# DLRM tower: Wl in five K chunks, the last relayout through DRAM scratch, and twenty idle matmuls in the tail

### Which function is being tuned?

```python
e = stack([tbl_n[ids[:, n]] for n in range(26)], axis=1)     # gathers
x = layer_norm(dense @ Wd.T, gd, bd)                         # 128
y = layer_norm(einsum('bnd,ed->bne', e, Ws), gs, bs)
y = layer_norm(einsum('bne,pn->bep', y, Wsi), gsi, bsi)      # 32 features p
T = concatenate([x[:, None, :], swapaxes(y, 1, 2)], axis=1)  # 33 x 128
Z = einsum('bnd,bmd->bnm', T, T)
out = layer_norm(Z[:, TRIL_I, TRIL_J] @ Wl.T, gl, bl)        # 528 -> 512, 384 are used
h = concatenate([out[:, :384], dense], axis=1)
h = maximum(h @ W_top1 + b_top1, 0)                          # 512
h = maximum(h @ W_top2 + b_top2, 0)                          # 256
return h @ W_top3
```

### What was edited?

- The 32 x 32 pairs are cut in blocks of 4 columns instead of 8, which leaves 576 rows instead of 640, in four and a half chunks. The rows for x and for the constants, which had a sixth chunk, move into the free half of the fifth; one of the 32 features is left out there, since their sum is zero, and its weights are folded into the others. Wl has 5 chunks (`ZQ`), 15 matmuls a tile instead of 18, and a relayout reads 9 pieces instead of 7.
- The 16th tile's relayout goes through the scratch: SP and POOL write two quarters each, then SP, POOL and ACT read the nine pieces.
- The end of tile 14's product moves from the step 0 after the last tile to step 7 of the last tile, and its statistics, norm, transposes (now to `p_emb`) and gain move forward with it. ACT's `h2_relu` of tile 13 moves behind the last square root.
- 12 matmuls whose result nobody reads stand before the last Z matmuls, and 8 before the transposes of the last tile.

```diff
-PAIR_Q = 8
+PAIR_Q = 4
 PAIR_CHUNKS = 5
-PAIR_PARTS = [(0, 16, 0, 0, 0), (16, 16, 0, 1, 0), (8, 16, 8, 2, 0), (24, 8, 8, 3, 0), (24, 8, 24, 3, 64),
-              (16, 16, 16, 4, 0)]
-ZQ = PAIR_CHUNKS + 1
-PAIR_PARTS.append((0, PROJ, PROJ, PAIR_CHUNKS, 0))
+PAIR_PARTS = [(0, 32, 0, 0, 0), (4, 28, 4, 1, 0), (28, 4, 28, 1, 112), (8, 24, 8, 2, 0), (24, 8, 24, 2, 96),
+              (12, 20, 12, 3, 0), (20, 12, 20, 3, 80), (16, 16, 16, 4, 0)]
+ZQ = PAIR_CHUNKS
+KEPT = PROJ - 1
+X_ROW = CONST_ROW + 2
+PAIR_PARTS.append((0, KEPT, PROJ, ZQ - 1, X_ROW))
 ZS_PARTS = [(0, 3), (3, ZQ)]
-WL_STEPS = {0: (0, 1), 1: (2, 3), 2: (4, 5)}
+WL_STEPS = {0: (0, 1), 1: (2, 3), 2: (4,)}
+LAST_READS = {"sp": (0, 2, 4, 7), "pool": (1, 5, 8), "act": (3, 6)}
+IDLE = {"stats": 8, "z": 12}
...
-        def last_move(queue, moves, name):
-            for (p0, n_p, q0, cc, row), j in moves:
-                n_q = PAIR_Q if cc < PAIR_CHUNKS else 2
-                queue.dma_start(zs[LAST % 2][row:row + n_p * n_q, cc, 32 * j:32 * j + 32],
-                                zt[LAST % 2][32 * j + p0:32 * j + p0 + n_p, q0:q0 + n_q, :]
-                                ).then_inc(last_z_in[name][cc], 16)
+        def pair_read(queue, b, i):
+            p0, n_p, q0, cc, row = PAIR_PARTS[i]
+            n_q = PAIR_Q if i < len(PAIR_PARTS) - 1 else 2
+            return queue.dma_start(zs[b][row:row + n_p * n_q, cc, :], scratch[b][p0:p0 + n_p, q0:q0 + n_q, :])
+        def last_reads(queue, name):
+            queue.wait_ge(last_z_out_sp, 32)
+            queue.wait_ge(last_z_out_pool, 32)
+            for i in LAST_READS[name]:
+                pair_read(queue, LAST % 2, i).then_inc(last_z_in[name][PAIR_PARTS[i][3]], 16)
+        def pair_write(queue, b, j):
+            return queue.dma_start(scratch[b][:, :, 32 * j:32 * j + 32], zt[b][32 * j:32 * j + 32, :, :])
...
# SP, after the tiles (POOL does the same with j = 2, 3)
             sp.wait_ge(zt_ready, TILES * CHUNKS)
-            last_move(sp, LAST_ON["sp"], "sp")
+            for j in (0, 1):
+                pair_write(sp, LAST % 2, j).then_inc(last_z_out_sp, 16)
+            last_reads(sp, "sp")
...
# PE, before_z
-                if k == 0 and exists(t - 2):
+                if k == 0 and exists(t - 2) and exists(t):
                     wl_matmul(t - 2, 2)
                 if k in (6, 7) and earlier(t - 1):
                     wl_matmul(t - 1, k - 6)
+                if k == 7 and is_last(t):
+                    wl_matmul(t - 1, 2)
...
# PE, step
+                if k == 1 and is_last(t - 1):
+                    idle_matmuls(p_out, IDLE["z"])
                 if k == 1 and exists(t - 3):
                     top3_matmul(t - 3)
                 if is_chunk(s - 2):
                     z_matmul(s - 2, k)
                 if not exists(t):
                     before_z(it, b, k)
+                if k == 0 and is_last(t - 1):
+                    top2_matmul(t - 3, 1)
+                    pe.wait_ge(zn_ready, LAST)
+                    for kc in range(ZK):
+                        last = nc.tensor.transpose(p_emb[:, kc * P:(kc + 1) * P], zn[:, kc * P:(kc + 1) * P],
+                                                   ident_sb[:])
+                    last.then_inc(z_tp, 1)
...
+            def idle_matmuls(bank_free, n):
+                for _ in range(n):
+                    nc.tensor.matmul(bank_free[:, 0:P], ident_sb[:], w2_sb[:, 0, 0:P], start=True, stop=True)
# PE, last_tile
                 top3_matmul(LAST - 1)
+                idle_matmuls(p_emb, IDLE["stats"])
...
# ACT, step
                 if k == 1 and is_last(t - 1):
-                    y_copy(t - 3)
+                    h2_relu(t - 3)
                 if is_chunk(s - 2):
                     z_copy(it, b, k)
                 if k == 1 and is_last(t - 1):
-                    act.wait_ge(zt_ready, TILES * CHUNKS)
-                    last_move(act, LAST_ON["act"], "act")
-                if k == 0 and exists(t - 3):
+                    y_copy(t - 3)
+                    last_reads(act, "act")
+                if k == 0 and exists(t - 3) and exists(t):
                     h2_relu(t - 3)
...
# DVE, step
+                if k == 7 and is_last(t):
+                    out_statistics(t - 1)
+                if k == 0 and is_last(t - 1):
+                    out_norm(t - 2)
-                if k == 2 and is_last(t - 1):
+                if k == 1 and is_last(t - 1):
                     dve.wait_ge(z_tp, LAST)
```

More of the change, by code:

```diff
@@ L36 @@
 ZCOLS = PROJ + 2
-EXTRA = 66
 CONST_ROW = 64
@@ L42 @@
 LAST_PAIR = TILES // 2 - 1
-PAIR_Q = 8
+PAIR_Q = 4
 PAIR_CHUNKS = 5
-PAIR_PARTS = [(0, 16, 0, 0, 0), (16, 16, 0, 1, 0), (8, 16, 8, 2, 0), (24, 8, 8, 3, 0), (24, 8, 24, 3, 64),
-              (16, 16, 16, 4, 0)]
-ZQ = PAIR_CHUNKS + 1
-PAIR_PARTS.append((0, PROJ, PROJ, PAIR_CHUNKS, 0))
+PAIR_PARTS = [(0, 32, 0, 0, 0), (4, 28, 4, 1, 0), (28, 4, 28, 1, 112), (8, 24, 8, 2, 0), (24, 8, 24, 2, 96),
[4 more added lines that the diff above has]
+PAIR_PARTS.append((0, KEPT, PROJ, ZQ - 1, X_ROW))
 ZS_PARTS = [(0, 3), (3, ZQ)]
 ZS_READS = [sum(lo <= cc < hi for _, _, _, cc, _ in PAIR_PARTS) for lo, hi in ZS_PARTS]
-WL_STEPS = {0: (0, 1), 1: (2, 3), 2: (4, 5)}
[L57 to L61, removed]
+WL_STEPS = {0: (0, 1), 1: (2, 3), 2: (4,)}
+LAST_READS = {"sp": (0, 2, 4, 7), "pool": (1, 5, 8), "act": (3, 6)}
+LAST_COUNT = {name: [16 * sum(PAIR_PARTS[i][3] == cc for i in reads) for cc in range(ZQ)]
+              for name, reads in LAST_READS.items()}
 LAST = TILES - 1
+IDLE = {"stats": 8, "z": 12}
 TOP1_PAIRS = [(mo, kc) for mo in range(TOP1 // P) for kc in range(ZK + DK)]
@@ L122, in dlrm_tower @@
         wlx_raw = sb("wlx_raw", [PROJ, MAXD])
-        wl_extra = sb("wl_extra", [EXTRA, MAXD])
+        wl_extra = sb("wl_extra", [P, MAXD])
         gain_p = sb("gain_p", [P, PAIR_CHUNKS])
@@ L129, in dlrm_tower @@
         sum_pq = sb("sum_pq", [P, PAIR_CHUNKS])
-        fold_z = sb("fold_z", [P, PAIR_CHUNKS, EXTRA])
-        fold_x = sb("fold_x", [PROJ, EXTRA])
+        fold_s = sb("fold_s", [P, PAIR_CHUNKS, PROJ])
+        fold_z = sb("fold_z", [P, PAIR_CHUNKS, P])
+        fold_gx = sb("fold_gx", [PROJ, PROJ])
+        fold_x = sb("fold_x", [PROJ, P])
         w1_sb = sb("w1_sb", [P, ZK + DK, TOP1])
@@ L163, in dlrm_tower @@
         xn = sb("xn_sb", [P, E])
-        x_sums = sb("x_sums", [EXTRA, P])
+        x_sums = sb("x_sums", [X_ROW, P])
         x_t = [sb(f"x_t{b}", [P, P]) for b in range(2)]
@@ L225, in dlrm_tower @@
         z_out = [sem(f"z_out{b}") for b in range(2)]
-        last_z_in = {name: [sem(f"last_z_{name}{cc}") for cc in range(ZQ)] for name in LAST_ON}
+        last_z_out_sp = sem("last_z_out_sp")
+        last_z_out_pool = sem("last_z_out_pool")
+        last_z_in = {name: [sem(f"last_z_{name}{cc}") for cc in range(ZQ)] for name in LAST_READS}
         last_hi_ready = sem("last_hi_ready")
@@ L353, in tile @@
                     for j in range(QUAD):
-                        sp.dma_start(scratch[1 - b][:, :, 32 * j:32 * j + 32], zt[1 - b][32 * j:32 * j + 32, :, :]
-                                     ).then_inc(z_out[1 - b], 16)
+                        pair_write(sp, 1 - b, j).then_inc(z_out[1 - b], 16)
                     sp.wait_ge(z_out[1 - b], (it + b) * (16 * QUAD))
-                    for p0, n_p, q0, cc, row in PAIR_PARTS:
-                        n_q = PAIR_Q if cc < PAIR_CHUNKS else 2
+                    for i, (_, _, _, cc, _) in enumerate(PAIR_PARTS):
                         part = 0 if cc < ZS_PARTS[0][1] else 1
-                        sp.dma_start(zs[1 - b][row:row + n_p * n_q, cc, :],
-                                     scratch[1 - b][p0:p0 + n_p, q0:q0 + n_q, :]).then_inc(zs_in[1 - b][part], 16)
+                        pair_read(sp, 1 - b, i).then_inc(zs_in[1 - b][part], 16)
             for t in range(TILES + 1):
@@ L365, in _ @@
             sp.wait_ge(zt_ready, TILES * CHUNKS)
-            last_move(sp, LAST_ON["sp"], "sp")
+            for part in range(2):
+                sp.wait_ge(zs_in[LAST % 2][part], (TILES // 2 - 1) * (16 * ZS_READS[part]))
+            for j in (0, 1):
+                pair_write(sp, LAST % 2, j).then_inc(last_z_out_sp, 16)
+            last_reads(sp, "sp")
             sp.wait_ge(y_ready, TILES)
@@ L386, in _ @@
             pool.wait_ge(zt_ready, TILES * CHUNKS)
-            last_move(pool, LAST_ON["pool"], "pool")
+            for part in range(2):
+                pool.wait_ge(zs_in[LAST % 2][part], (TILES // 2 - 1) * (16 * ZS_READS[part]))
+            for j in (2, 3):
+                pair_write(pool, LAST % 2, j).then_inc(last_z_out_pool, 16)
+            last_reads(pool, "pool")
         @block.tensor
@@ L420, in fold_matmul @@
                 for cc in range(2 * k, min(2 * k + 2, PAIR_CHUNKS)):
-                    nc.tensor.matmul(p_out[0:EXTRA, :], fold_z[:, cc, :], wl_raw[:, cc, :], start=cc == 0, stop=False)
```

(81 more changed lines are left out.)

### What did one profiled run look like?

One profiled execution on the slowest core, in us unless ns is written; L12 is line 12 of the kernel. 1 busy time (PEld: TensorE's weight loads), 2 busy tenths in 40 slices (PEclk: granted clock), 3 DMA queues, 4 the chain that ended last, 5 costly groups with the idle time before them and its releaser, 6 DMA issues.

```text
span 581.8 us, 19617 instructions
## 1 busy us (share of the span) xinstructions
PE 527.6 (91%) x7518; PEld 455.8 (78%) x7518; DVE 425.4 (73%) x1108; ACT 438.6 (75%) x1879; POOL 404.3 (69%) x432
## 2 busy tenths in 40 slices
PE   1679789999999999999999999999999999999987
PEld 0565677888788887888888788888888798888875
DVE  4487878777687877877787878777787777778632
ACT  1397788878787888878788887878788887878631
POOL 5777777777777777777777777777777777772040
PEclk9999989999999999999999999999999999999998
DMA  6311414233141423214141423314142322313010
GB/s 221 115 29 28 90 49 80 57 64 76 27 94 47 82 56 66 73 35 85 46 92 47 81 58 64 77 28 92 47 88 52 67 71 42 77 38 76 10 26 1
DMA packets 102534, 37.12 MB, mean 64 GB/s; under 512 B 79936, under 2 KB 95369, under 8 KB 102186
## 3 DMA queue, kind: packets, MB, share of 16 engines
q1 hardware_dynamic: 88243, 22.02, 17.0%
q0 software_dynamic: 13696, 13.81, 10.8%
q10 hardware_dynamic: 504, 0.06, 0.1%
HBM read 27.11 MB, written 8.36 MB: 61 GB/s over the span
## 4 chain that ended last, share of the span: by engine, by line
PE 55%; POOL 18%; ACT 10%; DVE 8%; issue 8%; DMA 1%; SPq 0%; DVEq 0%; ACTq 0%
POOL emb L381 18%; PE p_mlp L470 10%; PE p_y L572 9%; PE p_out L439 9%; PE p_y L561 7%; PE p_z L499 7%; PE p_mlp L478 5%; PE p_emb L398 3%; ACT top_in L796 2%; ACT y0sq L767 2%; DVE nbuf L1002 2%; ACT emb_hi L658 2%; DVE y0s L1017 2%; DVE zn_sb L878 1%; DVE v_sb L1023 1%
## 5 line engine op out<-in xcount | busy, mean ns | idle before, releaser
L381 POOL DMA_INDIRECT emb<-in_rows,idx_sb x416 | 397.6, 956 | 129.7 <-issue 126.5
L767 ACT ACTIVATE y0sq<-p_y 104x128 f32<-104x128 f32 x512 | 134.6, 286 | 14.4 <-PE p_y L561 13.5
L572 PE MATMUL p_y<-mix_sb,y0s 105*128 105x128 f32 x1024 | 139.0, 279 | 1.0 <-DVE y0s L1017 0.7
L572 PEld LDWEIGHTS p_y<-mix_sb,y0s 105*128 105x128 f32 x1024 | 126.7, 193 | 5.0 <-DVE y0s L1017 4.7
L767 ACT ACTIVATION_READ_ACCUMULATOR y0sq<-p_y 104x1 f32 x512 | 111.3, 218 | 0.0
L1002 DVE SCALAR_TENSOR_TENSOR nbuf<-p_y,gs_out,r_sb 128x512 f32<-128x512 f32 x128 | 96.2, 752 | 4.5
L1017 DVE TENSOR_TENSOR y0s<-p_y,r_sb 104x512 f32<-104x512 f32 x128 | 88.5, 691 | 4.5
L499 PEld LDWEIGHTS p_z<-nbuf 128*32 128x32 f32 x4096 | 44.6, 110 | 57.3 <-DVE nbuf L1002 38.9
L1000 DVE RECIPROCAL r_sb<-sd_sb 128x16 f32<-128x16 f32 x128 | 32.2, 251 | 76.4 <-ACT sd_sb L755 74.2
L1023 DVE TENSOR_REDUCE v_sb<-y1sq 128x16 f32<-128x512 f32 x128 | 86.4, 675 | 1.5 <-ACT y1sq L777 1.5
L777 ACT ACTIVATE y1sq<-p_y,gs_out 128x512 f32<-128x512 f32 x128 | 85.6, 669 | 2.1 <-PE p_y L572 2.1
(11 more groups left out here) (136 smaller groups left out, 752.7 us busy)
## 6 DMA issues: line engine op xcount, KB each, us to landing
z_pairs<-zt SPq DMA_DIRECT2D x60, 136.0 KB
emb<-in_rows,idx_sb POOLq DMA_INDIRECT x416, 2.4
zs<-z_pairs SPq DMA_DIRECT2D x60, 64.0 KB
dense_x<-in_dense SPq DMA_DIRECT2D x16, 128.0 KB
top_in<-in_dense SPq DMA_DIRECT2D x15, 128.0 KB, 2.1
zs<-z_pairs SPq DMA_DIRECT2D x45, 32.0 KB
wl_raw<-in_wl_pairs SPq DMA_DIRECT2D x1, 1280.0 KB, 6.0
w_sb<-in_w SPq DMA_DIRECT2D x1, 1280.0 KB, 9.2
```

Source lines behind the costliest of these rows:

```text
L381: nc.gpsimd.indirect_dma_start(emb[b][:, i, h, :], None, rows, bass.IndirectOffsetOnAxis(ap=idx[:, b, blk:blk + 1], axis=0),).then_inc(row ...
L572: last = nc.tensor.matmul(p_y1[m][:, g * P:(g + 1) * P], y0s[m][:, g, :], mix_sb[:].rearrange("r j p -> r (j p)"), start=True, stop=True)
L767: last = nc.scalar.activation(y0sq[:, m, g, :], p_y0[m][0:ROWS, g * E:(g + 1) * E], ACT.Square, accum_out=ss[:, m, g:g + 1])
```

### How long did it take before?

| what | before |
|---|---|
| median of 3 runs | 585.93 us |
| the profiled execution | 583.63 us, span 581.8 us |
| busy: PE, DVE, ACT, POOL | 91%, 73%, 75%, 69% of the span |
| POOL gathers (L381) | 416, busy 0.94 us and 0.30 us of issue between two of them |
| from the last copy to `zt` to the last chunk's cast (555.7 to 564.6 us) | 8.9 us |
| 20 matmuls of top layer 1 from 557.25 us on | 4.73 us |
| 8 matmuls of top layer 2 from 563.76 us on | 1.79 us |
| granted TensorE clock, 566 to 570, 570 to 573, 573 to 575, 575 to 577 us | 1.00, 0.89, 0.50, 0.81 |

### What happened to the run time?

The edit hardly moved the run time (-0.48%).

The change made the kernel faster, but little: 584.58 us (median of 22 runs) against 588.01 for the kernel before in the same session, ratio 0.9952 with a 95% interval of 0.9933 to 0.9970, or 2.8 us (the two medians alone lie 3.4 apart; all comparisons here go by the ratio). The forecast was 8. The profiled execution of the changed kernel took 586.0 us (span 583.9), that of before 583.63, so the two traces are compared by distances inside them and not by their ends.

A forecast was written before the change was run, and what follows sets the result against it. The prediction took GpSimd's gathers, with TensorE 4.8 us behind, to set the pace. Body 5.5, tail 1.5 net and clock 1.1 sum to 8.1 us off 585.93: about 578 us, range 574 to 582.5.

The forecast's parts named there:

- the tail, forecast to gain 2.6 us: After the last gather: 1.5 us net from reordering, relayout and shorter product, plus 1.1 from a kept clock.
- The body, 5.5 us: Tile loop: fewer TensorE matmuls gain up to 4.8 us before transposes wait for gathers, then 0.70 in tile 13's last step.
- the 4.8 us by which it runs behind the gathers: Tile loop: TensorE's lag behind the gathers, the most that nearly 10 us of removed matmuls can gain before transposes wait.
- 0.70 behind the last wait: Last tile, after transposes wait for gathers: tile 13's last step has three matmuls of `p_out` fewer, saving 0.70 us.
- The rival, ScalarE's wait for more reads: Five reads before ScalarE's first split cost about 0.7 us a tile, tail 3 us longer: 589 us; slower 0.04.
- TensorE's queue ahead of it is shorter: Tail: TensorE has less queued ahead of the last relayout's end; part of the 1.5 us net, no size of its own.
- net gain of 1.5 us: Tail: earlier tile 14 work, shorter queue and product saving 0.70, against a relayout of about 10 us instead of 8.9.
- 1.1 for the clock: Last tile's first layer: eight idle matmuls keep the clock, 12 matmuls take 2.7 us instead of 4.20, less up to 0.4.
- the earlier norm of tile 14: Tail: tile 14's product and norm move ahead; part of the 1.5 us net, no size of its own.
- The relayout through scratch, "about 10 us": Last tile: 5.9 us write to read, then some 4 for nine reads; about 10 behind the last copy, against 8.9.
- come no earlier than before: Tail: the last Z matmul, behind twelve idle matmuls of about 0.22 us each, was counted to come no earlier than before.

### Why was the prediction right about the body and wrong about the tail?

**Main cause of the outcome.** The kernel became 2.8 us faster (ratio 0.9952) and not 8 because the tail, forecast to gain 2.6 us, lost about 2.3 of what the body gained. With five chunks alone and the old tail the kernel took 579.92 us, ratio 0.9913, 5.1 us below before; the new tail on top of that costs 2.3. Two things account for most of the 5 us between gain and loss. The first is ScalarE's order: its two reads of the last relayout wait for the writes to the scratch, and tile 14's ReLUs stand behind them. With only these two reads moved to SyncE's queue the kernel took 580.1 us, ratio 0.9915, about 2.2 us less (a rough size, since the intervals just overlap). That brings it level with the old tail, and no further. The second is the relayout itself, which lands 14 us behind the last copy and not 10. With the two reads moved, TensorE starts the product with Wl at 561.40, waits for pieces twice more and ends at 567.36; at the 4.22 us that 18 matmuls took before, 15 take 3.5 without a wait, so some 2.4 us go to the landing. That is an estimate from one trace; no run made the relayout faster. A third, of 1 to 2 us in the traces, are the twelve idle matmuls ahead of the last copy; the times don't settle it.

**The body, 5.5 us: right in the mechanism, a little less in the traces.** The step was that three matmuls a tile off TensorE yield only the 4.8 us by which it runs behind the gathers, plus 0.70 behind the last wait. Five chunks alone brought 5.1 us, but this holds the shorter product of the last tile (0.70) and a slower last relayout, too, and does not give the body by itself. In the traces the last tile's first transposes moved from 15.2 to 19.4 us ahead of the last gather, 0.6 short of the earliest that the gathers allow, and of some 10 us of work taken off, no more came through. The 0.70 can't be seen: the matmuls of that step fell from 1.40 to 0.69, but from those transposes to the last copy the kernel with five chunks alone takes 43.7 us (507.51 to 551.24, the start in the chain), as before (511.59 to 555.31).

**The rival, ScalarE's wait for more reads: it came, and cost nothing that the times show.** ScalarE waits for the relayout in most tiles, up to 2.0 us, where it never did before. With three of the nine reads left out the waits vanished and the ratio was 0.9944, that of the whole change, since TensorE had this time to lose against the gathers. Only behind the gathers can it cost: in the trace of the changed kernel the wait for tile 14's relayout, until 534.65, stands on the chain, in that of the kernel with the two reads moved it doesn't. It may have taken the 0.70, which no run settles.

**"TensorE's queue ahead of it is shorter": the step that failed.** The forecast put the tail at a net gain of 1.5 us, beside 1.1 for the clock. Of this net only 0.70 less for the product and 1.1 more for the landing had a price; the other 1.9 had to come from the shorter queue and the earlier norm of tile 14. TensorE's work ahead of the product with Wl was counted, but not what releases it. The first layer of tile 14 ended at 559.7, earlier than before (562.0). Its ReLUs ran at 563.61, behind two DMA issues that waited for the scratch until 561.36. TensorE idled 3.3 us, and the granted clock behind that was 0.50 until about 570: the 8 matmuls of the second layer took 3.78 us instead of 1.79 (3.58 in the trace of the kernel with three reads left out, behind the same wait). The product started at 568.59, 14.1 us behind the last copy, where it had been 10.2. The Trainium skill, "TensorE: Matmul & The Clock Gate", Part 1, gives two levels, 1.2 and 2.4 GHz, with the lower after idling; this trace agrees, with 1.00 until the idle stretch and 0.50 behind it.

**The relayout through scratch, "about 10 us": 14.0, a term that was too small.** Counted like the forecast, from the end of the last copy, it took 14.0 (14.4 from its start). The writes take 6.5 (554.87 to 561.34), near the 5.9 allowed for, and the reads 7.5 instead of 4. In this trace the last to land is the piece with the rows for x. The DMA issues after the change (issues by tile and queue, KB each, us from issue to landing):

```profile
zs<-z_pairs POOLq DMA_DIRECT2D x1, 40.0 KB, 2.3
zs<-z_pairs SPq DMA_DIRECT2D x1, 32.0 KB, 2.3
zs<-z_pairs POOLq DMA_DIRECT2D x1, 31.0 KB, 4.6
```

The 31 KB for x take twice as long as 32 or 40 KB. The Trainium skill, "DMA: Bandwidth & Descriptors", "Why a DMA increments its semaphore by 16 and not by 1", says that a DMA uses the largest number of engines up to 16 that divides the slowest dimension on both sides, except that some copies issued by GpSimd get all 16 on trn2; this piece has 31 rows since one feature is left out, where it had 32 before, and GpSimd issues it. The 4.6 against 2.3 would fit the rule, but no run here gave the piece another shape, and the shape is not all: with ScalarE's reads on SyncE's queue a piece of 32 KB landed last, 3.5 us from its issue.

Two queues instead of one did not clearly shorten the writes: on SyncE's queue alone, with gathers beside them, those of tile 14 took 5.9 us before the change and 7.7 after it (521.47 to 529.20), and the last tile's on two queues 6.5. The Trainium skill, "Trainium Kernel Development and Optimization", Key Constraints, says that all queues share the same DMA engines and several issuers only save issue time; nothing here speaks against it, but no run put the last writes on one queue.

The direct moves were no way out: in the new blocks of four columns they are 36 instead of 28, and the last cast stood 14.3 us behind the start of the last copy with five chunks alone and 15.0 with the changed order, against 9.3 before. That is a price of the five chunks that the forecast did not see. With five chunks alone TensorE was waiting for the last chunk at the end, and still the kernel was 5.1 us faster. With direct moves and the changed order ScalarE did not wait either, but the kernel took 583.2 us (ratio 0.9971), 3.4 more than with five chunks alone: so freeing ScalarE pays only where the relayout's end leaves room, and the new order and the idle matmuls have a cost of their own there, which was not taken apart.

**The idle matmuls.** The eight ahead of the last transposes are worth what was forecast or more: 2.94 instead of 4.20 us for the 12 matmuls behind them, and 2.2 us more (ratio 0.9953 against 0.9915, overlapping intervals) when they were left out with ScalarE's reads already moved. The traces of these two kernels differ by 1.25 us from the product's end to the result. The forecast let the last Z matmuls, with the twelve ahead of them, come no earlier than before. They came later: the tile they wait for is ready at 551.33, and the idle matmuls end at 553.59. From the last tile's first transposes to the last copy pass 45.8 us after the change (508.66 to 554.46), 44.7 with ScalarE's reads moved and 43.0 without the twelve as well, against 43.7 before. Counted from the last gather, the last copy came 1.9 us earlier without them, but the measured gain of 0.7 us is within the uncertainty (0.9903 against 0.9915). In the kernel with five chunks and no idle matmuls the clock fell to 0.50 in the first layer of tile 14 (554 to 556 us), which is the case that the twelve guard against; in the changed kernel without the twelve it stayed at 1.00. Whether they pay on average is open.

The sum as it came out: the five chunks 5.1, where the forecast had 5.5 and 0.7 of the product, the clock behind the statistics at least 1.1 as forecast, and the rest of the tail a loss of more than 3 us instead of a gain of 0.8.

### What carries over to other kernels?

A DMA issue that waits for another DMA holds up everything behind it in that engine's order (here four ReLUs, from 559.7 to 563.6): put a relayout's second half on an engine that has nothing else to do, and when a matmul is moved ahead, follow who evacuates its result. Work taken off the engine that sets the pace pays only up to the next limit; the distance can be read before the change, as the time between a gather's landing and its first use. A finer cut of the pairs that saves matmuls makes more and smaller transfers, so each relayout that uses it has to be counted again.

### What did the runs show of the hardware that was not expected?

- Direct SBUF moves took longer to issue where they were more and smaller: SyncE issued 12 in 7.64 us before the change (0.64 each) and 15 in 11.75 us with blocks of four columns (0.78 each; 13.07 us for the 15 with the changed order).
- The gathers' pace is not the same in every execution: the last one started between 524.7 and 528.1 us in eight traces, at 525.7 and 528.1 in two kernels that differ only in the tail.
- Filler matmuls can hurt when they come too late: behind a wait that had already dropped the clock to 0.50, the eight ran at that clock, took 3.7 us instead of 2.0 and held up the transposes by about 2 us (575.07, with their first input ready near 572.7).
